# Context attentions: the first group's maxima turned and placed ahead of other groups' rows, and the residual bias added in eight spaced parts

**Profile.** How to read it: one execution, slowest core, us unless ns; L and a number is a source line. 1 busy time by engine, 2 the same in 40 slices (tenths; PEclk the granted TensorE clock), 3 DMA queues, 4 the chain that set the end, 5 groups by cost and what they waited for, 6 DMA issues and landing times. The chain is left out here.

```text
span 2680.2 us, 44681 instructions
## 1 busy us (share of the span) xinstructions
PE 2346.6 (88%) x16084; PEld 1248.4 (47%) x16088; DVE 1578.5 (59%) x2540; ACT 1132.0 (42%) x2058; POOL 1023.8 (38%) x800
## 2 busy tenths in 40 slices
PE   6788988677897997999999999967869999959998
PEld 5533335246896772333333333732712222248887
DVE  5778874654443335666666664356779999662222
ACT  3536665331012332444444444233536777821221
POOL 3621003312441114777777777121530000015665
PEclk8869999568998998999999999965979999979999
DMA  4422213439994563222222221443431211055665
GB/s 147 136 71 63 69 35 91 97 103 261 350 340 146 193 224 90 81 68 92 80 67 92 83 69 53 155 107 73 151 90 33 65 33 37 14 143 169 195 200 141
DMA packets 233132, 315.49 MB, mean 118 GB/s; under 512 B 56837, under 2 KB 173855, under 8 KB 232446
## 3 DMA queue, kind: packets, MB, share of 16 engines
q1 hardware_dynamic: 191692, 240.91, 28.7%
q0 software_dynamic: 35232, 66.39, 10.3%
q10 hardware_dynamic: 6034, 5.89, 0.8%
HBM read 215.59 MB, written 96.83 MB: 117 GB/s over the span
## 5 line engine op out<-in xcount | busy, mean ns | idle before, releaser
L1721 ACT ACTIVATE a_probs<-a_cols 128x512 f32<-128x512 f32 (+3 forms) x896 | 445.3, 549 | 239.6 <-PE a_cols L1659 162.2
L1735 DVE TENSOR_REDUCE a_mxw<-a_rows 128x2 f32<-128x1024 f32 (+1 forms) x448 | 475.5, 1099 | 63.8 <-PE a_rows L1617 37.4
L2187 DVE TENSOR_REDUCE a_mxw<-a_rows 128x2 f32<-128x1024 f32 x248 | 303.5, 1224 | 198.7 <-PE a_rows L1998 195.7
L2166 ACT ACTIVATE a_probs<-a_cols 128x1024 f32<-128x1024 f32 x256 | 261.9, 1025 | 256.6 <-PE a_cols L2043 240.6
L1979 POOL TENSOR_TENSOR a_sums<-a_sums,a_probs 128x1024 f32<-128x1024 f32 x128 | 309.5, 2418 | 97.7 <-ACT a_probs L2166 85.0
L2491 PE MATMUL e_psU<-e_xT,e_w 128*128 128x128 f32 (+1 forms) x1472 | 253.0, 331 | 10.0 <-issue 6.5
L2491 PEld LDWEIGHTS e_psU<-e_xT,e_w 128*128 128x128 f32 x1472 | 229.7, 195 | 30.9 <-issue 9.8
L1979 POOL TENSOR_TENSOR a_sums<-a_probs 128x1024 f32<-128x1024 f32 x64 | 150.3, 2348 | 83.7 <-ACT a_probs L2166 83.7
L1581 POOL DMA_DIRECT2D attn_scratch<-a_on x40 | 19.2, 486 | 419.3 <-DVE a_on L1773 419.1
L1659 PE MATMUL a_cols<-a_qs,a_ks 50*128 50x512 bf16 (+7 forms) x1120 | 170.2, 356 | 4.5 <-ACT a_probs L1721 4.3
L2505 PE MATMUL e_psD<-e_w,e_h 128*128 128x256 f32 x736 | 173.7, 379 | 0.0
(11 more groups left out here) (325 smaller groups left out, 3786.5 us busy)
## 6 DMA issues: line engine op xcount, KB each, us to landing
e_w<-in_w SPq DMA_DIRECT2D x46, 1024.0 KB
e_w<-in_w SPq DMA_DIRECT2D x69, 512.0 KB
qk_wide_scratch<-t_f SPq DMA_DIRECT2D x32, 512.0 KB
a_qs<-q_scratch SPq DMA_DIRECT2D x216, 64.0 KB, 2.3
vw_scratch<-t_v SPq DMA_DIRECT2D x8, 1040.0 KB
g_first_rows<-attn_scratch SPq DMA_DIRECT2D x32, 256.0 KB, 3.2
qk_wide_bf_scratch<-t_fb POOLq DMA_DIRECT2D x32, 256.0 KB, 3.0
g_first_rows<-attn_wide_scratch SPq DMA_DIRECT2D x8, 1024.0 KB, 5.5
```

The costliest lines, as they stand in the source:

```text
L1721: act.activation(pr[ug % RING][:, 2 * hp + e, c0:512], psC[(2 * at + e) % 3][:, 0:512 - c0], ACT.Exp, scale=scale).then_inc(ex_done, 1)
L1735: dve.tensor_reduce(mxw[w][:, a, hp, :, t % 4:t % 4 + 1], src[:, :, 0:n], AX.X, ALU.max).then_inc(s_free, 1)
L2166: act.activation(pr[i][:], psC[i % 2][:], ACT.Exp, scale=scale).then_inc(ex_done, 1)
L2187: dve.tensor_reduce(mxw[:, j % 2, :, j // 2:j // 2 + 1], src[:], AX.X, ALU.max).then_inc(s_free, 1)
```

**Starting point.**

| what | value |
|---|---|
| median of 3 runs | 2694.81 us (2687.4 to 2702.53) |
| the profiled execution, its span | 2681.9 us, 2680.2 us |
| PE, DVE, ACT, POOL busy | 88%, 59%, 42%, 38% of the span |
| mean granted clock of TensorE | 0.91 |
| exponentials of the two context attentions (128) | first 490.2, last 1868.9 us |
| their products by columns wait on the placed maxima, first stage | 8.1 us, once |

**Computes.**

```python
def _L0_xattn_ref(query, key, value, mask, Wq, bq, Wk, bk, Wv, bv, Wo, bo):   # 16 heads of 16; 2 x 1024 queries, 77 keys
    q, k, v = proj(query, Wq, bq), proj(key, Wk, bk), proj(value, Wv, bv)
    scores = jnp.einsum('bhqd,bhkd->bhqk', q, k) / np.sqrt(D_K)
    scores = jnp.where(m == 0, jnp.float32(-1000000000.0), scores)
    p_attn = jax.nn.softmax(scores, axis=-1)
    x = jnp.einsum('bhqk,bhkd->bhqd', p_attn, v)
    return x.transpose(0, 2, 1, 3).reshape(B, -1, H * D_K) @ Wo.T + bo
# the second layer's has no mask and is otherwise the same
```

**Change tried.** The turn of group 0's maxima comes right behind its fourth row step. SyncE issues the second half of group 1's rows, which ScalarE issued before, then places group 0's maxima, and only then fetches group 2. The rows of ones are copied from group 0's tile by small transfers instead of memsets. ScalarE computes one exponential early, and DVE zeroes a buffer after the fourth step. The bias is added in eight parts, in two attentions to the context and the first self-attention spaced over four groups, two parts in each; in the third kind of attention all eight follow one another at the start, as the four did.

```diff
-    def add(self, pool):
-        pool.wait_ge(self.loaded, 16)
-        for n in range(0, NT, 4):
-            pool.tensor_tensor(self.X[:, n:n + 4, :], self.X[:, n:n + 4, :], self.rows[:].broadcast_to([P, 4, D]), ALU.add)
+    def add(self, pool, part):
+        if part == 0:
+            pool.wait_ge(self.loaded, 16)
+        tiles = slice(part * NT // 8, (part + 1) * NT // 8)
+        pool.tensor_tensor(self.X[:, tiles, :], self.X[:, tiles, :], self.rows[:].broadcast_to([P, NT // 8, D]), ALU.add)
...
         slots.append(("step", n // 4, n % 4))
-        if n % 4 == 0 and n:
+        if n == 3:
+            slots.append(("turn", 0, 0))
+        elif n % 4 == 0 and n > 4:
             slots.append(("turn", n // 4 - 1, 0))
...
+        def place_ones(eng, p):
+            for e in range(2):
+                row = slice(64 * e + CROSS_MAX, 64 * e + CROSS_MAX + 1)
+                eng.dma_start(qs[p][row, 0].rearrange("r m w t -> r (m w t)"), G["first_q"][row, 0].rearrange("r m w t -> r (m w t)")
+                              ).then_inc(ones_placed[p], 16)
...
-                    if masked and g < 4:
-                        sp.wait_ge(ones_set[g], 2)
...
+                if masked:
+                    place_ones(sp, 2)
+                    place_ones(sp, 3)
+                sp.wait_ge(*scores_from)
+                load(sp, 1, 1)
+                place(0)
                 fetch(2)
-                place(0)
                 prefetch.load(sp)
...
-                if masked:
-                    pool.memset(qs[1][96:128, 0], 1.0).then_inc(ones_set[1], 1)
-                    for p in (2, 3):
-                        for e in range(2):
-                            pool.memset(qs[p][64 * e + 32:64 * e + 64, 0], 1.0).then_inc(ones_set[p], 1)
                 late_bias.load(pool)
                 for g in range(NG - 1):
-                    if g == 1:
-                        late_bias.add(pool)
+                    if 1 <= g <= 4:
+                        pool.wait_ge(o_done, 2 * g + 1)
+                        late_bias.add(pool, 2 * (g - 1))
                     pool.wait_ge(o_done, 2 * (g + 1))
+                    if 1 <= g <= 4:
+                        late_bias.add(pool, 2 * (g - 1) + 1)
...
                         pe.wait_ge(main_ld[p], 16 * n_ld * (g // 4 + (p > 0)))
+                        if masked and 0 < g < 4:
+                            pe.wait_ge(ones_placed[p], 32)
...
             def _(act):
                 if masked:
-                    act.wait_ge(ones_set[1], 2)
+                    place_ones(act, 1)
                 act.wait_ge(*scores_from)
                 load(act, 1, 0)
-                load(act, 1, 1)
+                act.activation(early[:], G["eps"][:], ACT.Exp)
...
             def _(dve):
-                if masked:
-                    dve.memset(qs[1][32:64, 0], 1.0).then_inc(ones_set[1], 1)
-                dve.memset(divided[:], 0.0)
...
                 for n in range(AHEAD):
                     run(n)
+                    if n == 3:
+                        dve.memset(divided[:], 0.0)
```

More of the change, by code:

```diff
@@ L1103, in slots_of @@
             return [("turn", NG - 1, 0)] if n == NP else []
-        return [s for s in (("step", n // 4, n % 4), ("turn", n // 4 - 1, 0)) if s in at_slot and (s[0] == "step" or n % 4 == 0)]
+        turn = [("turn", 0, 0)] if n == 3 else [("turn", n // 4 - 1, 0)] if n % 4 == 0 and n > 4 else []
+        return [("step", n // 4, n % 4)] + turn
     with Stage(nc, tag) as st:
@@ L1116, in cross_attention_stage @@
         psO = st.ps("out", [P, 512])
-        ones_set = [st.sem(f"ones_set{p}") for p in range(4)]
+        early = st.sb("early", [P, 1])
+        ones_placed = [st.sem(f"ones_placed{p}") for p in range(4)]
         main_ld = [st.sem(f"main_loaded{p}") for p in range(4)]
@@ L1575, in _ @@
                 for g in range(NG - 1):
-                    if g == 1 and late_bias:
-                        late_bias.add(pool)
                     p = g % 3
+                    if late_bias and 1 <= g <= 4:
+                        pool.wait_ge(o_done, 2 * g + 1)
+                        late_bias.add(pool, 2 * (g - 1))
                     pool.wait_ge(o_done, 2 * (g + 1))
+                    if late_bias and 1 <= g <= 4:
+                        late_bias.add(pool, 2 * (g - 1) + 1)
                     for dst, src in stores(g, range(H)):
@@ L1960, in _ @@
                 late_bias.load(pool)
-                late_bias.add(pool)
+                for eighth in range(8):
+                    late_bias.add(pool, eighth)
                 def step(front, back):
```

**Predicted.** The prediction took the start-up of the first groups to hold the two context-attention stages; ending them about 6.9 and 3.0 us earlier, 10 us of 2694.81 in all, gave about 2685 us, range 2674 to 2695.

**Outcome.** The edit saved 0.8% of the run time.

The changed kernel takes 2667.93 us (median of 9 runs, 2660.09 to 2675.05) against 2693.65 us before (9 runs): a ratio of 0.992, 95% interval 0.9902 to 0.9937. Timed again with others on another occasion it took 2660.94 against 2688.19 us, 0.9892 (0.9875 to 0.9909). (The ratio with its interval is not the quotient of the two medians, which is 0.990 here.)

A forecast was written before the change was run, and what follows sets the result against it.

The forecast's parts named there:

- The bias on GpSimd was off the path and stays off it.: GpSimd's bias adds: eight parts delay each group's store by about a microsecond, hidden by three output buffers.
- the sum: Two context attentions: stages end about 6.9 and 3.0 us earlier through earlier second placings, 10 us in all.
- The earlier start: Context attentions: first placing some 5.4 and 5.7 us earlier, stages ending about 6.9 and 3.0 us earlier.
- its first term: First context attention: second group's maxima placed from 486.7 instead of 493.60, stage ending about 6.9 us earlier.
- The slower outcome: Both context attentions: queueing of first placing and late group 2 rows lose some 3 us each, about 2701 us; chance 0.06.

The follow-up runs named there:

- the second pair: Whole change and spaced bias alone (old start of the context attentions), timed side by side against the kernel before: 2660.94 and 2673.08 us against 2688.19.
- the new start alone: Changed start of the two context attentions, bias as before in four pieces back to back, against the kernel before: 2690.33 us against 2685.38, ratio 1.0007.

**Why the prediction was wrong.**

The prediction said 2685 us, between 2674 and 2695, about 10 us less than before; measured were 2667.93 us, 0.992 (0.9902 to 0.9937) of before. It gave a chance of 0.30 to a gain of over 0.5%; that gain came, but about half or more of it from a step that the prediction had ruled out.

**The step that failed: "The bias on GpSimd was off the path and stays off it."** Its eight parts had no term in the sum. It was on the path, through DVE, and taking it off is the main cause of the gain. With the bias spaced and nothing else changed, the kernel took 2673.22 us against 2685.38 (0.9947), and 2673.08 against 2688.19 in a second timing (0.9948): 12 to 15 us. GpSimd added the output bias in four adds of 2.3 us that followed one another without a gap. A divide on DVE (the multiplication of the outputs by the inverse sums, 0.43 us alone, both operands in SBUF) that fell into them took up to 8.91 us. DVE ran nothing else meanwhile, so the next maxima, their turn on TensorE (which stood 6.26 us) and the group's placing all came late. GpSimd's adds were judged by their own place, behind a store and far ahead of the stage that needs the residual, and not by what they do to the engine beside them. The trace of before already had the row: the divide's line has a median of 426 ns and a longest of 8909 ns.

**It is the spacing, not the shorter pieces.** With the changed kernel's eight parts put back in a row, divides took 9.28 and 9.32 us and the time was that of before (0.9993), the new start included. In the changed kernel the parts are placed behind the end of a divide, so that none is running when the next divide comes.

**It is the operands read from SBUF.** With GpSimd's adds replaced by memsets at the same place, the two divides that ran among them took 0.42 us each, and the kernel was 9.2 us faster (0.9963) without any spacing. The Trainium skill, "SBUF — State Buffer", section "Who interferes with whom", says that a DVE instruction with two SBUF inputs contends with a GpSimd instruction that reads SBUF and not with one that only writes it. These rows agree: 8.91 us beside the adds, 0.42 beside the memsets. Beside the adds of the kernel before, DVE's reciprocals (0.25 us) and its transposes out of SBUF (0.71 us), with one operand there, kept their time. A copy within SBUF did not: 0.175 us as a rule, it took 0.59 us in the one case beside the adds and 1.85 us in the one beside the memsets. So what holds for the divide does not hold for all of DVE.

**The earlier start was a gain of the forecast's order, but its first term was too large.** The prediction let each context attention end as much earlier as its second group's maxima are placed: 6.9 and 3.0 us. Counted from the last store of the stage before, they were placed 5.07 and 3.21 us earlier. In the first stage the sum had no term for SyncE's new work ahead of the first placing: the copies of ones took it 3.23 us and group 1's second half of rows 3.32 us, so the placing started at 476.47 although DVE had the two parts of the maxima ready at 474.99. The reading of the kernel before was incomplete there too: the fetch of group 2 was not alone ahead of the first placing, as the parts were ready only at 480.55 (the placing began at 482.87), behind a step that waited for group 1's rows. Against the kernel with the spaced bias and the old start, the two stages are 3.65 + 2.57 = 6.2 us shorter in one pair of traces and 7.5 us in another; the medians of the second pair differ by 12.1 us, and what makes up the difference stays open.

**The two parts are not a sum.** The new start with the old bias gave nothing (1.0007); with the divides free it was worth 12.1 us in one timing and, by ratios, some 7 us in another. In the traced execution of the new start alone, a divide in the first context attention took 8.88 us, where before two lost 2.3 us together, and the stage was 2.0 us longer than before in spite of its earlier start. The divide began 0.66 us into the first add; before, one that began 0.61 us into it was through behind that add. Whether the shift or chance made the difference isn't shown.

**The slower outcome did not come.** The prediction feared that the first placing would queue behind group 1's second half of rows, and that group 2's rows would hold the step ahead of the second turn. The first did happen in the first stage, where the placing stood 1.5 us behind those rows. The second hardly did: that step waited 0.34 us in the first stage and not at all in the second.

**What to carry to other kernels.**

Background work on GpSimd that reads SBUF is not free merely because nobody waits for its result: look on DVE, in the same stretch, for two-operand instructions whose longest duration is many times their shortest. The median can hide it. In the second layer's self-attention of the changed kernel, DVE's maximum of two 128x8 tiles in SBUF has a shortest duration of 167 ns and a median of 953; 31 of the 32 ran into another add of GpSimd, and each of these ended 0.02 to 0.03 us behind that add. What they cost the kernel wasn't measured. Where the work can't move, put each piece right behind the end of such an instruction, with room up to the next, rather than only cutting it up. And before a gain at a stage's start is summed up, ask what stands behind it: a start worth some 6 us or more here was worth nothing until the collision was gone.

**What the runs showed of the hardware.**

In all traces, each divide that ran into adds of GpSimd ended 0.28 to 0.30 us behind the end of one of them, but not always of the one that was running when it began. Five lost to the whole row of pieces: 8.91, 8.88 and 8.76 us beside four adds of 2.3 us, 9.28 and 9.32 us beside eight of 1.26 us. The Trainium skill, "SBUF — State Buffer", section "SBUF: two separate sides", says that whichever of the two instructions starts first has the shared ports for its whole instruction. By that alone a divide would wait for the rest of one piece, at most 2.3 or 1.3 us. These five measurements differ: where pieces follow one another without a gap, the wait can last through all of them. It doesn't always. Two divides of the kernel before, of 2.03 and 1.10 us, came through behind the add that was running, and the add behind it then took 2.53 and 2.54 us instead of 2.35. Those of 2.59 us (before) and 2.34 us (with the new start alone) began beside the last add, so they had no more than one to wait for. What decides whether a divide comes through behind one piece or behind all isn't shown. The moment at which it began hardly explains it: the 2.03 us one began 0.61 us into the first add and the 8.91 us one 0.64 us into it.
